# Phis shared by VectorE and GpSimd, the softmax output turned on TensorE, and the last rank chain over four steps

## What was changed

- Of the q/k groups of blocks 2 to 7, those with an odd number get their phi from GpSimd, in two operations (a minimum in place, then an addition); VectorE keeps the rest. Consumers wait on the semaphore of the engine that made the phi.
- The mean of x1 and its square are computed by GpSimd (`x1_bias`), and ScalarE takes the variance inside its logarithm; VectorE's `x1_mean` and `x1_var` go, and so does its copy of the mean.
- VectorE's order in a period: one phi instead of two ahead of `normalise`, the score straight behind the router, then its other phi and the rank.
- TensorE's second v group stands ahead of the score spread instead of behind the rank sums.
- The softmax output is turned by eight TensorE transposes and copied out by ScalarE (kind `o`) instead of by a DMA.
- The last rank sums, one-hots and picks are spread over steps 0 to 3. The second sequence's loads and projections start two steps later, `add_attn` and `keep_selected` stand ahead of `row_max`, one output projection moves from step 53 to 54, and the two accumulation banks trade places.

```diff
-OP1 = (46, 53)
+OP1 = (46, 54)
...
-    if 8 <= u < 12:
-        r += [("t", 28 + u, 0), ("t", 28 + u, 1)]
-    r += [sel[i] for i in range(24) if 12 + i * 20 // 24 == u]
+    if 10 <= u < 14:
+        r += [("t", 26 + u, 0), ("t", 26 + u, 1)]
+    r += [sel[i] for i in range(24) if 14 + i * 18 // 24 == u]
...
+        if OP0[qt] - 1 == u:
+            r += [("o", 0, qt)]
+    for qt in range(2):
+        if OP1[qt] - 1 == u:
+            r += [("o", 1, qt)]
+    if u == 62:
+        r += [("o", 1, 2)]
...
+def phi_by_gpsimd(key):
+    return key[1] >= 2 and key[2] % 2 == 1
...
+            def x1_bias(m):
+
+                i = m % 2
+                e.wait_ge(s_nb, m + 1)
+                if m >= 2:
+                    e.wait_ge(s_br, m - 1)
+                    e.wait_ge(s_sum, 2 * m - 2)
+                e.tensor_tensor(bmv.c(i, 1), xmean.c(2 * m, 1), bnb.c(i, 1),
+                                ALU.subtract).then_inc(s_bm, 1)
+                e.wait_ge(s_bm, 2 * m + 1)
+                e.tensor_tensor(bm2.c(0, 1), bmv.c(i, 1), bmv.c(i, 1), ALU.mult
+                                ).then_inc(s_bm, 1)
+                e.wait_ge(s_bm, 2 * m + 2)
+                e.tensor_scalar(bvb.c(2 * i, 1), bm2.c(0, 1), -1.0, EPS_LN,
+                                ALU.mult, ALU.add)
+                e.tensor_scalar(bvb.c(2 * i + 1, 1), bm2.c(0, 1), -(1.0 + EPS_LN),
+                                EPS_LN * EPS_LN, ALU.mult, ALU.add).then_inc(s_bst, 1)
...
+            def phi(key):
+
+                blk, g = key[1], key[2]
+                p = PHI[key]
+                wait_evicted(e, key)
+                if g == 1:
+                    e.wait_ge(s_A, 8 * (blk - 1))
+                    for i in range(2):
+                        e.wait_ge(s_kT[i], 32 * (blk - 1))
+                a = (p % 2) * 1024
+                e.tensor_scalar(er.c(a, 512), er.c(a, 512), 1.0, None, ALU.min
+                                ).then_inc(s_pmin, 1)
+                e.wait_ge(s_pmin, PHI_N[key])
+                e.tensor_tensor(
+                    qk.ap(qk_at(blk, g >= 8, 0, g % 8), (1024, 4), (1, 128)),
+                    er.ap(a, (128, 4), (1, 128)), er.ap(a + 512, (128, 4), (1, 128)),
+                    ALU.add).then_inc(s_phg, 1)
...
+                mine = [k_ for k_ in period_groups(n) if k_ in PHI and phi_by_gpsimd(k_)]
+                if n >= 1:
+                    x1_bias(n - 1)
+                for key in mine[:1]:
+                    phi(key)
                 if n >= 2:
                     default_row(n - 2)
                     split_gain(n - 2)
+                for key in mine[1:]:
+                    phi(key)
...
-                e.tensor_tensor(bmv.c(2 * i, 1), xmean.c(m, 1), bnb.c(i, 1),
-                                ALU.subtract).then_inc(s_bm, 1)
-                e.wait_ge(s_bm, 2 * m + 1)
-                e.tensor_tensor(bm2.c(0, 1), bmv.c(2 * i, 1), bmv.c(2 * i, 1),
-                                ALU.mult).then_inc(s_bm, 1)
-
-            def x1_var(m):
-                e.wait_ge(s_bm, 2 * m + 2)
-                e.wait_ge(s_bsq, m + 1)
-                e.scalar_tensor_tensor(bmv.c(2 * (m % 2) + 1, 1), bss.c(0, 1), 1.0 / D,
-                                       bm2.c(0, 1), ALU.mult, ALU.subtract
-                                       ).then_inc(s_bst, 1)
...
-                    x1_mean(n - 1)
-                for key in groups[:2]:
+                for key in groups[:1]:
                     phi(key)
                 normalise(n)
                 last_pair_state(n)
                 if n >= 1:
                     router(n - 1)
-                    x1_var(n - 1)
-                if groups:
-                    phi(groups[2])
+                    score(n - 1)
+                for key in groups[1:]:
+                    phi(key)
                 if n >= 2:
                     rank_tile(n - 2)
                 if 19 <= n < 23:
                     for c in range(4 * (n - 19), 4 * (n - 19) + 4):
                         one_hot(0, c, gm.c(512 + 512 * (c % 4), 512) if c % 4 < 3
                                 else oh4.c(0, 512))
-                if n >= 1:
-                    score(n - 1)
-                if groups:
-                    phi(groups[3])
...
+                for qt in range(4):
+                    if u == OP0[qt] + 1:
+                        add_attn(0, qt)
+                for qt in range(2):
+                    if u == OP1[qt] + 1:
+                        add_attn(1, qt)
+                if 11 <= u < 15:
+                    keep_selected(36 + u - 11)
                 row_max(u)
...
+                if u == 2:
                     rank_add(31, pj[2], 32)
                     e.wait_ge(s_rank, 30)
                     for c in range(16):
                         one_hot(1, c, gm.c(512 * (c % 4), 512))
+                if u == 3:
                     add_picks(True, pj[2], 48, 32)
                     token_ids(1)
-                if 5 <= u < 9:
-                    x_stats(36 + u - 5)
-                if 6 <= u < 10:
-                    x_shift(36 + u - 6)
-                if 9 <= u < 13:
-                    keep_selected(36 + u - 9)
+                if 7 <= u < 11:
+                    x_stats(36 + u - 7)
+                if 8 <= u < 12:
+                    x_shift(36 + u - 8)
                 v = u - LAG - 1
                 if v >= 0 and v % 8 in (2, 5, 7):
...
+                elif key[0] == "o":
+                    k8 = 4 * key[1] + key[2]
+                    if k8 >= 2:
+                        e.wait_ge(s_g, GI[("op", (k8 - 2) // 4, (k8 - 2) % 4, 1)] + 1)
+                    e.copy(oTf.c((k8 % 2) * 1024, 1024), src.bitcast(BF16)[:, 0:1024]
+                           ).then_inc(s_eva, 1)
...
+                e.activation(bln.c(0, 1), bss.c(0, 1), ACT.Ln, bias=bvb.c(2 * i, 1),
+                             scale=1.0 / D)
+                blg.up(e.activation(bln.c(1, 1), bss.c(0, 1), ACT.Ln,
+                                    bias=bvb.c(2 * i + 1, 1),
+                                    scale=(1.0 + EPS_LN) / D))
...
+                elif kind == "o":
+                    k8 = 4 * key[1] + key[2]
+                    e.wait_ge(s_fon, 3 * (k8 + 1))
+                    for k in range(8):
+                        r = e.matmul(dst.bitcast(BF16)[:, k * 128:(k + 1) * 128],
+                                     of.c((k8 % 2) * 1024 + k * 128, 128),
+                                     identb.c(0, 128), start=True, stop=True,
+                                     is_transpose=True)
...
-                    e.wait_ge(s_foT[k4 % 2], 16 * (k4 // 2 + 1))
+                    wait_evicted(e, ("o", b, qt))
...
                 turn_o(n)
+                for key in vs[1:]:
+                    group(key)
                 if n >= 1:
                     spread_scores(n - 1, pO5[:, 0:128])
                 if n >= 2:
@@ -1664,8 +1720,6 @@
                 if 19 <= n < 23:
                     for c in range(4 * (n - 19), 4 * (n - 19) + 4):
                         pick(0, c, gm if c % 4 < 3 else oh4, pO5, O_PK)
-                for key in vs[1:]:
-                    group(key)
...
-                if u == 1:
+                if u == 2:
                     rank_sums(31, pj[2], 32, False)
+                if u == 3:
                     for c in range(16):
                         pick(1, c, gm, pj[2], 48)
```

More of the change, by code:

```diff
@@ L74, in tail_groups @@
 def tail_groups():
-    r = [("op", 1, qt, hf) for qt in (2, 3) for hf in range(2)]
-    r += [("u", 0, 16), ("u", 0, 17), ("u", 0, 18), ("h", 1, 2), ("u", 0, 19),
-          ("h", 1, 3), ("u", 0, 20), ("u", 0, 21)]
+    r = [("op", 1, 2, 0), ("op", 1, 2, 1), ("o", 1, 3), ("u", 0, 16), ("op", 1, 3, 0),
+         ("op", 1, 3, 1), ("u", 0, 17), ("u", 0, 18), ("h", 1, 2), ("u", 0, 19),
+         ("h", 1, 3), ("u", 0, 20), ("u", 0, 21)]
     r += [("u", 1, c) for c in range(NC)]
@@ L118 @@
         PHI[_k] = len(PHI)
+def phi_by_gpsimd(key):
+    return key[1] >= 2 and key[2] % 2 == 1
+PHI_KEYS = list(PHI)
+PHI_N = {}
+_pv = _pg = 0
+for _k in PHI:
+    if phi_by_gpsimd(_k):
+        _pg += 1
+        PHI_N[_k] = _pg
+    else:
+        _pv += 1
+        PHI_N[_k] = _pv
 def unit(u):
@@ L245, in build_program @@
         amv, aln, ars = small(2), small(1), small(1)
-        bmv, bln, br, bs = small(4), small(2), small(2), small(2)
+        bmv, bvb, bln, br, bs = small(2), small(4), small(2), small(2), small(2)
         bss, bm2, bnb = small(1), small(1), small(2)
         dof, dns = small(1), small(1)
-        xmean = small(32)
+        xmean = small(64)
         acc, sumw = small(2), small(1)
@@ L286, in build_program @@
         score_pair = (pXY, pOO)
-        sum_bank = (pj[2], pS)
+        sum_bank = (pS, pj[2])
         dense_bank = ((pj[0], pj[1]), (pj[2], pS), (pX, pY), (pO5, pO6))
@@ L313, in build_program @@
         s_g, s_eva, s_evv, s_phi = sem("s_g"), sem("s_eva"), sem("s_evv"), sem("s_phi")
+        s_phg, s_pmin = sem("s_phg"), sem("s_pmin")
```

(62 more changed lines are left out.)

5 lines of the change are left out of this document (removed).

## The program it belongs to

```
x = x + layernorm(linear_attention(layernorm(x)))       # 2048 causal tokens, 16 heads of 64
    # phi(z) = elu(z) + 1 on q and k; out = (S q) / (z q), then w_out
x = x + layernorm(ffn(layernorm(x)))
    # scores = x @ w_router; the top 512 tokens of each sequence are taken
    # h = rmsnorm(x_sel); causal softmax attention among the 512; W_out
    # h2 = rmsnorm(x_sel + attn); silu(h2 W1) * (h2 W2) @ W3; put back by index
```

## Where the time went without the edit

| what | value |
| --- | --- |
| median of the runs | 1345.11 us |
| profiled execution | 1344.18 us, span of the slowest core 1342.6 us |
| PE busy | 1045.0 us (78%) |
| DVE busy | 744.5 us (55%) |
| ACT busy | 570.0 us (42%) |
| POOL busy | 172.9 us (13%) |
| granted TensorE clock, mean of each core | 0.881 to 0.888 |

### Its profile

The page is one execution under the profiler, slowest core; times in us unless marked ns, Lnnn a source line. Parts: engine busy times, 40 slices in busy tenths (PEclk is TensorE's granted clock), DMA queues, the critical chain, the costliest instruction groups (busy, mean ns, idle before and its releaser), DMA issues.

```text
span 1342.6 us, 22341 instructions; the slowest of 8 cores (1335.3 to 1342.6 us)
## 1 busy us (share of the span) xinstructions
PE 1045.0 (78%) x6660; PEld 500.7 (37%) x6660; DVE 744.5 (55%) x1816; ACT 570.0 (42%) x1191; POOL 172.9 (13%) x373
## 2 busy tenths in 40 slices
PE   3797778887878879787887875659465769999994
PEld 1343344443433334344444432334132334444442
DVE  3445667776676767677776665555344461033343
ACT  2564444655554455445544332236244353333111
POOL 3000111101011010101213111101010002013010
PEclk9899888998888879888988877759776889999997
DMA  9943444343433524223453713526772244955011
GB/s 228 171 87 72 98 116 88 102 111 79 103 87 76 115 63 112 79 71 103 105 108 87 140 66 55 123 73 117 128 137 62 47 88 76 163 79 152 16 63 47
DMA packets 143653, 130.70 MB, mean 97 GB/s; under 512 B 114566, under 2 KB 115078, under 8 KB 142768
## 3 DMA queue, kind: packets, MB, share of 16 engines
q1 hardware_dynamic: 125136, 78.70, 25.1%
q0 software_dynamic: 17824, 50.33, 19.3%
q10 hardware_dynamic: 576, 0.24, 0.1%
HBM read 114.56 MB, written 20.97 MB: 101 GB/s over the span
## 4 chain that ended last, share of the span: by engine, by line
PE 56%; DVE 20%; issue 11%; DMA 5%; ACT 5%; DVEq 1%; SPq 1%; ACTq 0%; POOLq 0%
PE pj L1447 14%; PE pj L1497 11%; PE pOO L1528 9%; PE pj L1455 8%; DMA arena<-arena 4%; DVE arena L835 3%; DVE arena L773 3%; DVE arena L808 2%; PE pj L1748 2%; PE pj L1481 2%; PE pXY L1513 2%; PE pOO L1748 1%; PE pXY L1748 1%; ACT arena L1183 1%; DVE arena L743 1%
## 5 line engine op out<-in xcount | busy, mean ns | idle before, releaser
L1447 PE MATMUL pj<-arena 128*128 128x512 bf16 x1280 | 296.6, 386 | 4.4 <-DVE arena L900 2.7
L1455 PE MATMUL pj<-arena 128*128 128x512 bf16 x640 | 192.3, 459 | 6.0 <-DVE arena L1042 6.0
L1447 PEld LDWEIGHTS pj<-arena 128*128 128x128 bf16 x1280 | 123.4, 99 | 154.2 <-issue 17.0
L1497 PE MATMUL pj<-arena 128*128 128x512 bf16 (+1 forms) x704 | 162.4, 390 | 8.8 <-DVE arena L1042 5.0
L705 DVE SCALAR_TENSOR_TENSOR arena<-arena 128x512 bf16<-128x512 f32 x128 | 89.7, 701 | 87.0 <-ACT arena L1183 85.4
L1528 PE MATMUL pOO<-arena 128*128 128x512 bf16 x512 | 133.3, 407 | 2.5 <-DVE arena L793 2.0
L716 DVE TENSOR_TENSOR arena<-pXY,arena 128x512 bf16<-128x512 f32 x128 | 82.0, 682 | 66.7 <-PE pXY L1513 66.3
L1455 PEld LDWEIGHTS pj<-arena 128*128 128x128 bf16 x640 | 68.3, 112 | 99.5 <-issue 52.7
L1497 PEld LDWEIGHTS pj<-arena 128*128 128x128 bf16 (+1 forms) x704 | 68.5, 100 | 96.3 <-issue 22.0
L1589 PE MATMUL pOO<-arena 128*128 128x128 f32 x31 | 12.2, 393 | 113.6 <-DVE arena L785 113.6
L502 POOL TENSOR_SCALAR arena<-arena 128x1 f32<-128x1 f32 x32 | 8.0, 251 | 666.1 <-DVE arena L785 666.1
(11 more groups left out here) (190 smaller groups left out, 1554.1 us busy)
## 6 DMA issues: line engine op xcount, KB each, us to landing
arena<-x_in SPq DMA_DIRECT2D x64, 512.0 KB, 4.5
out<-arena SPq DMA_DIRECT2D x32, 512.0 KB, 5.2
arena<-w POOLq DMA_DIRECT2D x23, 256.0 KB, 5.4
arena<-w POOLq DMA_DIRECT2D x10, 512.0 KB, 15.1
arena<-w POOLq DMA_DIRECT2D x5, 1024.0 KB, 21.4
arena<-aqk POOLq DMA_DIRECT2D x16, 256.0 KB, 13.1
arena<-fqk POOLq DMA_DIRECT2D x16, 256.0 KB, 8.0
arena<-av POOLq DMA_DIRECT2D x2, 1024.0 KB, 29.8
```

What stands on the lines that cost most here:

```text
L1447: r = e.matmul(dst[:, 0:512], wa.c(key[2] * 1024 + k * 128, 128), xlnT.c(base + k * 512, 512), start=(k == 0), stop=(k == 7))
L1455: r = e.matmul(dst[:, 0:512], xlnT.c(base + k * 512 + (key[1] % 4) * 128, 128), wa.c(16384 + key[2] * 4096 + k * 512, 512), start=(k == 0) ...
L1497: r = e.matmul(dst[0:m, 0:512], src.c(a + k * m, m), xlnT.c(b * 4096 + k * 512, 512), start=(k == 0), stop=(k == 7))
```

## Measured

Change in run time: -3.0%.

The kernel takes 1305.58 us (four runs, 1302.68 to 1311.31) beside 1345.78 us for the kernel before: 40.2 us less, ratio 0.9695, 95% interval 0.9636 to 0.9754. The forecast was 85 us less.

A forecast was written before the change was run, and what follows sets the result against it. TensorE was taken as busiest but halted each period by VectorE's queue before the score spread; afterwards the cycle closes over score, rank_tile and rank_add. Savings 67 + 10 + 8 = 85 us, so 1260 us; range 1230 to 1295 us.

The forecast's parts named there:

- the direction: Whole kernel: faster than before, chance 0.94; within 1% 0.03, slower 0.03.
- the wait that would go: TensorE's halt before the score spread in the attention periods: 113.6 us over 31 periods, about 3.7 us each.
- about 10 us a period: GpSimd's work in a period, with 2 us estimated for a two-step phi; said to fit inside the period.
- The feared way to slower: GpSimd phis take twice 2 us, ScalarE's evictions and TensorE wait, 24 periods grow 1 us each: 1370 us; slower 0.03.
- 2.8 us in each full period, 67 us in all: 24 full attention periods: v group fills the halt, phis and mean leave VectorE, score comes earlier; 67 us saved.
- 1.4 us of clock: Second v group after the halt takes 3.30 us against 1.89 us; filling the wait keeps the clock up.
- the rank closes the loop: Periods after the change: the cycle closes over score, rank_tile and rank_add; no separate size given.
- 8 us in the softmax steps: Output's DMA turn goes (9.3 us), ScalarE gains eight copies of about 1 us, rank chain spread; together about 8 us.
- the rank sums' 11.5 us: Softmax steps: spreading the last rank chain frees some of 11.5 us.
- The seven other periods: Attention periods besides the 24 full ones: about 1.5 us less in each, 10 us in all.

## Afterwards

### Why the prediction was right and wrong

**The main cause of the 40 us.** The change is 40.2 us faster (1305.58 against 1345.78 us), and most of it is the softmax part: put alone into the kernel before, it took 1322.22 us, 25.3 us less than that kernel beside it. The traces put the rest in the periods: 12 us in the 24 full ones (553.9 to 541.6 us), 7 in the first four, with 2 us lost after the softmax steps.

**Right: the direction, and the wait that would go.** The halt before the score spread, the small matmul that hands a tile's router scores to all partitions, fell from 113.6 to 5.3 us, and the v group put ahead of it runs in 1.89 us instead of 3.30 us. GpSimd's time came out as forecast, too: about 10 us a period were expected, and it was busy 257.46 us in 24 periods, though each phi took 2.9 us and not 2. The feared way to slower stayed small: on one core ScalarE waited 7.0 us in the full periods for a buffer that GpSimd's phi held, and TensorE not once for ScalarE there.

**Wrong: 2.8 us in each full period, 67 us in all; it was 0.5 us each, 12 in all.** The forecast let the moved v group fill the halt with 1.9 us of work and keep 1.4 us of clock, let two phis a period leave VectorE at no price to VectorE's other work, and put 2.8 us on this together. Two steps failed: the halt was not filled but moved, and the phis on GpSimd were not free for VectorE.

First, the halt moved. TensorE stopped waiting for the score and waits for the rank instead, 42.4 us in the full periods on one core, where it had waited 92.0 us at the spread. The 1.4 us of clock did not come back either. The v groups gained 30.5 us (472 to 379 ns a matmul) and the output projection that now follows the halt lost 25.0 us (396 to 473 ns). TensorE's mean granted clock in these periods was 0.90 and 0.91, and its busy time 457 and 454 us. The move of the v group alone, made in the kernel before, brought 7.7 us. With the whole change but all phis left on VectorE the full periods took 552.2 us, only 2 us less than in the kernel before. That the rank closes the loop was in the forecast, but not its price: putting VectorE's second phi behind the rank saved 10 us of these periods, to 531.3 us.

Second, GpSimd's phis were mis-sized, in what they do to others above all. A phi there takes 2.9 us (1521 and 1377 ns), not 2 us, and VectorE's operations that lie beside GpSimd's work take longer: the router 1733 ns in place of 1217, a product on one column up to 957 ns in place of 220. In the full periods this came to 28 us, so that VectorE was as busy with 48 phis (380.79 us) as with 96 (381.42 us). The forecast had put it at nothing. Moving the phis, 31 us of VectorE's time, was worth 11 us of the kernel: with all phis back on VectorE it took 1316.40 us. The second phi also ends behind the row update, and the next block's scores waited 13.7 us for it at five borders. At the first gathered rows VectorE waited 8.6 us for a gather that GpSimd issues behind its phis, a wait that the kernel before did not have. With GpSimd's phis cut to 32 of 512 columns, all waits and the order kept, the full periods took 510.7 us and the kernel 1275.13 us, 31 us less in those periods: the larger part of the 55 us that were missing. With the second phi of VectorE behind the rank as well it took 1262.64 us. That this is near the forecast 1260 us is chance, since most of GpSimd's phi work is left out there.

The Trainium skill, "SBUF — State Buffer", section "Who interferes with whom", states that a VectorE instruction with two SBUF inputs contends with a GpSimd instruction that reads SBUF, and that one with at most one SBUF input outside the two-port modes does not. The traces agree: the router, with two inputs from SBUF, was stretched, while the masks and the normalisation, which read PSUM and SBUF, kept their 682 and 552 ns, though GpSimd worked beside them for 18.4 and 32.4 us of the full periods.

How the 31 us split between overlap and lateness stays open. The cut phis gave VectorE back only 15 us of busy time, the router still taking 1619 ns; on one core TensorE idled 24.7 us less, 13.7 us of it at the borders and 6.6 us at the rank. With both of GpSimd's full phis ahead of its row update the borders no longer waited (the six last periods of a block took 136.0 us instead of 146.7), but the rank's compares were stretched further (476 to 628 ns, 411 to 546 ns) and the kernel took 1315.71 us, 10 us more. Both cost time, and there one was bought with the other.

**Wrong in size: 8 us in the softmax steps.** They gave 25 us. The term counted one DMA wait (9.3 us; the copy that replaces it is waited for 2.5 us) and some of the rank sums' 11.5 us, of which 9.3 us stayed. It did not count TensorE's waits for VectorE's evictions in these steps, 21.9 us together, which fell to 1.4 us with the softmax part alone; 4.1 us of waiting for ScalarE at the turned x groups is left. The change moves these evictions ahead of the row maximum, which would do this, but it starts the loads later, too, and no run separates the two.

The seven other periods were put at 10 us and gave 6.4 us, 6.8 in the first four and nothing in the last.

### What to carry to other kernels

When a wait is to be filled, follow the loop to the next wait before counting the gain: the wait and the low clock behind it may only change places. The gain is known when the time of one whole round has been worked out in the new order. Work moved from VectorE to GpSimd is worth its time on VectorE less what it stretches there; look which of VectorE's operations will lie beside it, and whether those are on the chain. A queue that serves several consumers in order (phi, row update, gather) makes each as late as the sum of what stands ahead.

### What the runs showed of the hardware

- GpSimd's minimum on 128x512 f32 took 1.48 us where nothing was seen to hold it (1521 ns in the mean), while its multiply-and-add on twice the columns (128x1024 f32) took 1.19 us. With 32 columns the minimum took 282 ns, so a column costs about 2.6 ns ((1521 - 282) / 480).
- A VectorE operation on 128x1 took 0.95 us instead of 0.22 us beside a GpSimd addition; that addition, begun while VectorE's router ran, itself took 1.98 us instead of 1.26 us, so both sides can lose. It was the one that began second that lost: where the addition began first, in 16 of 24 periods, it kept its 1.26 or 1.27 us and the router took 1.53 to 2.27 us; where the router began first, in 6, it kept its 1.21 or 1.22 us and the addition took 1.98 to 2.34 us. The lost time stands in the trace as a longer instruction, not as a wait.
- VectorE's compare with an accumulated sum over one SBUF operand (23 in the full periods) took 26.5 to 26.7 us in all in every kernel; GpSimd was busy beside it for 24.6 us of that in the kernel after and not at all in the kernel before.
